# Second attention layer: denominators from a ones feature instead of count matmuls, with unread matmuls between

## What was changed

The last feature of each group of layer-two values is overwritten with ones after everything that needs the true feature has read it, so the values matmul yields the denominator as its last row. The rows of layer one are layer-normed, so the 64 features of a row sum to nearly zero, and the lost feature is minus the sum of the others: the weights that turn the accumulated rows are folded to take that into account (`fold`, 65 columns, the last one for the denominator). The last group has no `count` and no `turn_den` of its own any more; exp buffers there are released by a semaphore of the values matmuls. The core's own last feature is kept aside and put back for the residual. Sixteen unread matmuls (`keep_warm`) are put behind the values matmuls of tiles 6 to 21 of the last group. The guard of the last part is worked off at six steps per tile instead of three, and its row is spread ahead of the quad's values matmuls and copied at tile 22 instead of 24.

```diff
--- before.py
+++ after.py
@@ -74,8 +74,10 @@
     ROWS_AT, VAR_AT, KEYS_AT, LAST_KEYS_AT = 26, 3, 9, 8
     LAST_ACC_AT, LAST_DEN_AT = 2, 4
     LAST_AT = 9
-    LAST_EXP_NEG_AT, LAST_SQUARES_AT, LAST_WEIGHTS_AT = 8, 10, 14
+    LAST_EXP_NEG_AT, LAST_SQUARES_AT, LATER_WEIGHTS_AT, LAST_WEIGHTS_AT = 8, 10, 13, 14
     LAST_SUMS_AT, LAST_KEEP_SUMS_AT, LAST_TURN_AT, LAST_GUARD_AT = 12, 16, 16, 19
+    LAST_SPREAD_AT, LAST_KEEP_U_AT = 20, 22
+    WARM = range(6, 22)
 
     with ExitStack() as ctx:
         def sb(name, shape, dt):
@@ -154,6 +156,9 @@
         last_dens = sb("last_dens", [P, 4, GT], F32)
         last_stats = sb("last_stats", [P, 6, GT], F32)
         pairs_ident = sb("pairs_ident", [P, F], F32)
+        fold_ident = sb("fold_ident", [P, P], F32)
+        fold = sb("fold", [P, F + 1], F32)
+        own_last = sb("own_last", [P, GT, 1], F32)
         den_rows = sb("den_rows", [P, 1], F32)
         key_weight = sb("key_weight", [P, 1], F32)
         parts = sb("parts", [P, 4, GT], F32)
@@ -208,6 +213,12 @@
         sum_done = sem("sum_done")
         sum_kept = sem("sum_kept")
         primed = sem("primed")
+        ones_put = sem("ones_put")
+        own_last_kept = sem("own_last_kept")
+        fold_ident_made = sem("fold_ident_made")
+        fold_done = sem("fold_done")
+        fold_made = sem("fold_made")
+        spent = sem("spent")
         early_weighed = sem("early_weighed")
         early_weight_made = sem("early_weight_made")
         guard_done = sem("guard_done")
@@ -334,11 +345,11 @@
 
         def den_copy(m):
 
-            return (2, 4)[m + 1] if m <= 0 else m + 5 if m < G - 1 else (13, 15, 16)[m - G + 1]
+            return (2, 4)[m + 1] if m <= 0 else m + 5 if m < G - 1 else 13
 
         def sums_out(c):
 
-            return score[0] if c == 16 else acc[(0, 0, 1, 1, 0, 0, 1, 0, 1, 0, 1, 0, 0, 1, 1, 0)[c]]
+            return acc[(0, 0, 1, 1, 0, 0, 1, 0, 1, 0, 1, 0, 0, 1, 1)[c]]
 
         def rows_of(g):
 
@@ -350,11 +361,17 @@
 
         def turned(m):
 
-            return acc[m % 2][:, B // 2:].rearrange("p (t f) -> p t f", t=GT)
+            if m < FIRST:
+                return acc[m % 2][:, B // 2:].rearrange("p (t f) -> p t f", t=GT)
+            return folded(m)[:, :, 0:F]
+
+        def folded(m):
+
+            return acc[m % 2][:, B - GT * (F + 1):].rearrange("p (t f) -> p t f", t=GT)
 
         def turned_den(m):
 
-            return acc[m % 2][:, P:P + GT] if m < LAST else score[0][:, 0:GT]
+            return acc[m % 2][:, P:P + GT] if m < FIRST else folded(m)[:, :, F]
 
         def last_room(m):
 
@@ -559,6 +576,14 @@
                     summed(pool.tensor_tensor(tmp_b[:, :, :], values[1][:, OWN, :],
                                               over(w_all[:, 1, QUERIES, :], GT), ALU.mult),
                            rows_of(g) + 3)
+                    pool.tensor_scalar(own_last[:, :, :], values[1][:, OWN, F - 1:F], 1.0, None,
+                                       ALU.mult).then_inc(own_last_kept, 1)
+                    pool.wait_ge(own_last_kept, 1)
+                put_ones(g)
+
+            def put_ones(g):
+
+                pool.memset(values[1][:, queries_at(g), F - 1:F], 1.0).then_inc(ones_put, 1)
 
             def add_rest():
 
@@ -621,6 +646,8 @@
             take_power(1)
             normalise_last()
             add_keys(G - 1)
+            pool.wait_ge(normed, G)
+            put_ones(G - 1)
             join_keys()
             take_power(2)
 
@@ -640,7 +667,10 @@
                 act.wait_ge(filled, k + 1)
                 if k >= PROBS:
 
-                    act.wait_ge(counted, (k - PROBS) // QUADS + 1)
+                    if k - PROBS < G * T:
+                        act.wait_ge(counted, (k - PROBS) // QUADS + 1)
+                    else:
+                        act.wait_ge(spent, k - PROBS - G * T + 1)
                 n, jt = divmod(k, T)
                 nc.scalar.activation(probs[:, k % PROBS, :], score[k % BANKS][:, :], ACT.Exp,
                                      bias=d_col[:, layer_of(n), jt:jt + 1], scale=BIG
@@ -666,6 +696,11 @@
                 act.wait_ge(far_rows_turned, 1)
                 nc.scalar.copy(far_rows[:, :], acc[(NEAR - 1) % 2][0:far_rows.shape[0], 0:P]
                                ).then_inc(far_rows_kept, 1)
+
+            def keep_fold():
+                act.wait_ge(fold_done, 1)
+                nc.scalar.copy(fold[:, 0:F], acc[(NEAR - 1) % 2][:, P:P + F]
+                               ).then_inc(fold_made, 1)
 
             def keep_u(m):
 
@@ -805,7 +840,7 @@
                     keep_sums(guard=None if n in LATE else n + 1, den=n - 1)
                 if n > 0 and n in LATE and jt == KEEP_SUMS_AT:
                     keep_sums(guard=n + 1)
-                if n >= 2 and jt == (WEIGHTS_AT if n < G else LAST_WEIGHTS_AT - 1):
+                if n >= 2 and jt == (WEIGHTS_AT if n < G else LATER_WEIGHTS_AT):
                     make_weights1(n - 2)
                 if 0 < n < G and jt == CUT_AT:
                     cut(n - 1)
@@ -822,23 +857,21 @@
                         make_weights1(G - 1)
                     if jt == LAST_KEEP_SUMS_AT:
                         keep_sums(guard=LAST)
-                    if jt == SPLIT:
+                    if jt == LAST_KEEP_U_AT:
                         keep_u(LAST)
-                    if jt == SPLIT + 2:
+                    if jt == SPLIT + 3:
                         keep_acc(FIRST)
-                    if jt == SPLIT + 4:
-                        keep_sums(den=FIRST)
                     if jt == SPLIT + 7:
                         keep_sum_T()
                 if (n == NEAR - 2 or n == G - 1) and jt == due(KEEP_S_AT, n):
                     keep_s(n + 1)
                 if n == NEAR - 1 and jt == KEEP_ROWS_AT:
                     keep_far_rows()
+                    keep_fold()
                 if 0 < n < G and jt == due(KEEP_U_AT, n):
                     keep_u(n + 1)
                 exp_step(k)
             exp_parts()
-            keep_sums(den=LAST)
             keep_acc(LAST)
             exp_last(LAST)
 
@@ -1200,28 +1233,33 @@
                 dve.tensor_scalar(parts[:, 2:4, :], parts[:, 0:2, :], 0.0, None, ALU.min
                                   ).then_inc(parts_made, 1)
 
+            def own_rows_back():
+
+                dve.wait_ge(own_last_kept, 1)
+                dve.wait_ge(used, nth(FIRST))
+                step(dve.tensor_copy(values[1][:, OWN, F - 1:F], own_last[:, :, :]))
+
             def join_parts():
 
 
                 empty, den, whole, by = (last_dens[:, i, :] for i in range(4))
                 weights = [parts[:, 2 + i, :] for i in range(2)]
                 dve.wait_ge(parts_exped, 1)
-                dve.wait_ge(sums_turned, den_copy(FIRST) + 1)
+                dve.wait_ge(turn_done, nth(FIRST))
                 dve.wait_ge(sum_done, 2)
                 dve.tensor_tensor(den, turned_den(FIRST), weights[0], ALU.mult).then_inc(den_read, 1)
                 dve.wait_ge(normed, G)
-                at = step(dve.tensor_tensor(tmp_a[:, :, :], over(acc[FIRST % 2][:, P + F:2 * P], GT),
+                at = step(dve.tensor_tensor(tmp_a[:, :, :], over(acc[FIRST % 2][:, P:P + F], GT),
                                             wide(empty), ALU.mult))
                 dve.wait_ge(den_read, nth(FIRST))
                 step(dve.scalar_tensor_tensor(out=den, in0=empty, scalar=float(N), in1=den,
                                               op0=ALU.mult, op1=ALU.add))
                 dve.wait_ge(dve_step, at)
-                dve.wait_ge(turn_done, nth(FIRST))
                 for t in range(GT):
                     at = step(dve.scalar_tensor_tensor(out=tmp_a[:, t, :], in0=turned(FIRST)[:, t, :],
                                                        scalar=weights[0][:, t:t + 1],
                                                        in1=tmp_a[:, t, :], op0=ALU.mult, op1=ALU.add))
-                dve.wait_ge(sums_turned, den_copy(LAST) + 1)
+                dve.wait_ge(turn_done, nth(LAST))
                 dve.wait_ge(dve_step, at)
                 at = step(dve.tensor_tensor(whole, turned_den(LAST), weights[1], ALU.mult))
                 dve.wait_ge(dve_step, at)
@@ -1293,6 +1331,12 @@
                 dve.tensor_reduce(den_rows[:, :],
                                   ident[:, :].rearrange("p (q c) -> p c q", q=QUADS)[:, WINDOWS, :],
                                   AX.X, ALU.add).then_inc(turners_made, 1)
+                dve.wait_ge(dve_step, steps[0])
+                step(dve.tensor_copy(fold[:, F:F + 1], pairs_ident[:, F - 1:F]))
+                mine(dve.tensor_scalar(fold_ident[:, :], ident[:, :], ident[:, F - 1:F], None,
+                                       ALU.subtract))
+                dve.memset(fold_ident[:, F - 1:F], 0.0).then_inc(fold_ident_made, 1)
+                dve.memset(fold_ident[:, P - 1:P], 0.0).then_inc(fold_ident_made, 1)
 
             dve.memset(ones[:, :], 1.0).then_inc(ones_made, 1)
```

(54 more changed lines are left out.)

## What the kernel has to compute

```python
def layer0(x, entities, adj, W, a):
    scores = (x @ W @ a[:64])[:, None] + (entities @ W @ a[64:])[None, :]
    e = where(adj > 0, leaky(scores, 0.2), -9e15)
    return elu(softmax(e, axis=1) @ entities + x)
def layer1(h, adj, W, a):
    Wh = h @ W.T
    e = leaky_relu((Wh @ a[:64])[:, None] + (Wh @ a[64:])[None, :], 0.2)
    return elu(softmax(where(adj > 0, e, -9e15), axis=1) @ Wh)
x = layernorm(x + layer0(x, entities, adj, W0, a0))
x = layernorm(x + layer1(x, adj, W1, a1))      # layernorm: (x - mean) / sqrt(var + eps)
```

## Where the time went without the edit

| | |
|---|---|
| measured time, median of 3 runs | 347.26 us (346.02 to 347.32) |
| profiled execution: its time, its span on the slowest core | 345.69 us, 343.9 us |
| spans of the 8 cores | 341.4 to 343.9 us |
| TensorE matmul busy | 308.1 us, 90% |
| VectorE busy | 283.0 us, 82% |
| ScalarE busy | 223.3 us, 65% |
| GpSimd busy | 143.7 us, 42% |
| mean granted TensorE clock, of full speed | 0.965 to 0.973 |

### Its profile

One profiled execution on the slowest core, in us unless ns is written; L12 is line 12 of the kernel. 1 busy time (PEld: TensorE's weight loads), 2 busy tenths in 40 slices (PEclk: granted clock), 3 DMA queues, 4 the chain that ended last, 5 costly groups with the idle time before them and its releaser, 6 DMA issues.

```text
span 343.9 us, 5730 instructions; the slowest of 8 cores (341.4 to 343.9 us)
## 1 busy us (share of the span) xinstructions
PE 308.1 (90%) x1954; PEld 90.7 (26%) x1954; DVE 283.0 (82%) x578; ACT 223.3 (65%) x441; POOL 143.7 (42%) x205
## 2 busy tenths in 40 slices
PE   3377789968999999999999999999999999999990
PEld 2122122322222322222232222223222222422340
DVE  3698388756988899989989998998999989889725
ACT  0035259456478688768867876886798767676730
POOL 8763001401126724862672386238227830714001
PEclk9996599998999999999999999999999999999997
DMA  7999999999999999999599689920000000000000
GB/s 156 167 176 170 176 191 172 173 190 178 166 170 173 167 178 166 159 175 165 108 164 170 125 129 186 184 56 3 0 3 0 0 2 0 4 0 0 2 0 15
DMA packets 6490, 37.95 MB, mean 110 GB/s; under 512 B 746, under 2 KB 1150, under 8 KB 2238
## 3 DMA queue, kind: packets, MB, share of 16 engines
q0 software_dynamic: 4608, 33.56, 57.8%
q1 hardware_dynamic: 1854, 4.04, 5.1%
HBM read 71.01 MB, written 0.14 MB: 207 GB/s over the span
## 4 chain that ended last, share of the span: by engine, by line
PE 45%; DMA 15%; DVE 13%; issue 11%; another core or an unknown queue 7%; ACT 4%; POOL 4%; POOLq 0%; SPq 0%; ACTq 0%; DVEq 0%
PE acc L1477 21%; PE sums L1490 10%; DMA edges<-in_adj_dram 10%; DVE score L1034 9%; PE score L1459 7%; DMA x<-in_nodes_dram 6%; PE sums L1426 3%; ACT probs L645 2%; POOL values L508 2%; PE acc L1450 1%; PE acc L1511 1%; PE acc L1426 1%; POOL edges L423 1%; DVE logs L959 0%
## 5 line engine op out<-in xcount | busy, mean ns | idle before, releaser
L1034 DVE SCALAR_TENSOR_TENSOR score<-s_row,nd_col,edges 128x512 f32<-128x512 f32 x288 | 226.4, 826 | 27.7 <-ACT probs L645 24.9
L645 ACT ACTIVATE probs<-score,d_col 128x512 f32<-128x512 f32 x288 | 182.9, 689 | 62.5 <-PE score L1459 62.4
L1477 PE MATMUL acc<-probs,values 128*64 128x512 f32 x576 | 143.4, 617 | 0.0
L1490 PE MATMUL sums<-probs,den_ones 128*9 128x512 f32 x576 | 69.3, 593 | 0.0
L1459 PE MATMUL score<-u_rows,ones_b 32*128 32x512 bf16 x288 | 52.1, 391 | 7.8 <-DVE score L1034 6.0
L1477 PEld LDWEIGHTS acc<-probs,values 128*64 128x64 f32 x576 | 35.5, 138 | 59.9 <-issue 47.4
L1459 PEld LDWEIGHTS score<-u_rows,ones_b 32*128 32x128 bf16 x288 | 13.1, 91 | 83.2 <-DVE score L1034 58.8
L423 POOL DMA_DIRECT2D edges<-in_adj_dram x32 | 18.0, 576 | 23.9 <-DVE score L1034 23.1
L514 POOL TENSOR_TENSOR stats<-stats,half_neg 128x4 f32<-128x4 f32 x7 | 9.4, 1349 | 25.2 <-DVE stats L1270 25.2
L1490 PEld LDWEIGHTS sums<-probs,den_ones 128*9 128x9 f32 x576 | 11.9, 90 | 29.7 <-issue 29.5
L506 POOL TENSOR_TENSOR values<-values,x 128x256 f32<-128x256 f32 x7 | 5.1, 729 | 30.9 <-ACT values L714 30.9
(11 more groups left out here) (225 smaller groups left out, 278.5 us busy)
## 6 DMA issues: line engine op xcount, KB each, us to landing
edges<-in_adj_dram POOLq DMA_DIRECT2D x32, 1024.0 KB, 28.9
s_row<-far_rows_dram SPq DMA_DIRECT2D x5, 256.0 KB, 5.8
values<-in_entities_dram SPq DMA_DIRECT2D x1, 1024.0 KB, 7.9
x<-in_nodes_dram SPq DMA_DIRECT2D x1, 640.0 KB, 18.9
nodes_T_sb<-in_nodes_T_dram SPq DMA_DIRECT2D x3, 128.0 KB, 12.2
x<-in_nodes_dram SPq DMA_DIRECT2D x1, 256.0 KB, 12.1
x<-in_nodes_dram SPq DMA_DIRECT2D x1, 128.0 KB, 19.1
out_dram<-values SPq DMA_DIRECT2D x1, 128.0 KB, 1.7
```

The source lines that it names most:

```text
L645: nc.scalar.activation(probs[:, k % PROBS, :], score[k % BANKS][:, :], ACT.Exp, bias=d_col[:, layer_of(n), jt:jt + 1], scale=BIG).then_inc ...
L1034: dve.scalar_tensor_tensor(out=score[k % BANKS][:, :], in0=s_row[:, n % 2, :], scalar=nd8_col[:, layer_of(n), jt:jt + 1], in1=edges[:, edg ...
L1477: ins = pe.matmul(acc[m % 2][h:h + HALF, :], values[layer_of(n)][:, jt, :], probs[:, k % PROBS, :], start=k < first_step(m) + 2, stop=k >= ...
L1490: last = pe.matmul(sums[q * QUAD:q * QUAD + WINDOWS + 1, :], den_ones[:, :], probs[:, (b * QUADS + q) % PROBS, :], start=b * QUADS == firs ...
```

## On the chip

The edit cost 1.3% of the run time.

The kernel became slower: 352.6 us, median of 4 runs (350.71 to 352.8), against 347.29 us (346.02 to 347.65) before. The ratio is 1.0129, with a 95% interval of 1.0082 to 1.0176. The forecast of 342.0 us (339.8 to 344.8) was on the wrong side. Medians are of all runs, ratios of the fast ones alone, so that a ratio is not the quotient of the medians beside it.

A forecast was written before the change was run, and what follows sets the result against it. Forecast: VectorE's scores pace tiles 6 to 21 of the last group, a full TensorE queue the stretch behind tile 21; -6.5 + 1.1 - 0.2 + 0.3 = -5.3 us gives 342.0 us, range 339.8 to 344.8.

The forecast's parts named there:

- sixteen unread matmuls cost about 4 us, 0.25 us each: Beside tiles 6 to 21 of the last group: added TensorE work of about 4 us, where VectorE then sets the pace.
- 6.5 us earlier for the last values matmul: Last group, after about 296 us: removing counts and denominator turnings brings its end forward by about 6.5 us together.
- its last score, which the forecast put near 322.5 us: Last group: VectorE's last score would come near 322.5 us, early enough.
- a quad of counts takes TensorE 1.05 us: Last group: each removed quad of counts frees 1.05 us of TensorE; eight quads, 8.4 us.
- The rival through the clock: Behind tile 21, TensorE granted 1.2 GHz for the last 15 us: about 349 us; any slower kernel was given 0.04.
- The tail, +1.1 - 0.2 us: Kernel end: five small VectorE operations stand behind the last turn, +1.1 us; denominators no longer hold it up, 0.2 us.
- Ones and folded weights, at most 0.3 us: Ones written by GpSimd and the folded weights: an added cost of at most 0.3 us.

## Looking back

### Why the prediction was wrong

**The main cause.** The change puts sixteen unread matmuls, each 128 columns wide, between values matmuls that are 64 columns wide and otherwise run two at a time. Each one separates its neighbours: a tile costs TensorE 1.32 us instead of 0.47 us, 16 x 0.85 = 13.6 us. Of the 0.85 us, 0.53 us is the lost overlap (a tile that runs alone takes 1.00 us, 319.86 to 320.86 us), and 0.32 us the unread matmul with the way back to the next tile (320.86 to 321.18 us). Against that stand the 8.4 us of counts that the change removes and the 1.05 us of the first part's turned denominators: about 4 us more of TensorE's work. Without the unread matmuls the kernel took 346.5 us instead of 352.6 us, ratio 0.9953 instead of 1.0129; with the same matmuls made 64 columns wide in the same places it took 346.35 and 347.82 us. The width is what makes them dear.

In time, as against work, the traces give it from the start of the last group's first values matmul to the end of its last, on cores with the clock at 1.00 from 305 us to there:

| kernel | us, first to last values matmul |
|---|---|
| before | 34.5 (all eight cores) |
| after | 37.9 (six cores) |
| after, with the unread matmuls 64 columns wide (same half) | 31.4 (two cores) |
| after, without them, and the order of a quad 0, 2, 1, 3 | 31.2 (two cores) |

By the last row the rest of the change was worth 3.3 us, and the sixteen unread matmuls cost 6.7 us. The end of the kernel costs another 0.8 us on every core.

**The step that failed: sixteen unread matmuls cost about 4 us, 0.25 us each, all beside tiles 6 to 21, where VectorE sets the pace and hides them.** The price came from score fills that follow one another. It is right for an unread matmul among its like: behind the quad each took 0.24 us, and a second one in the same gap 0.22 us. It left out what the matmul does to its neighbours. The rows of the kernel before held the clue: eight records of 0.61 us mean in 1.94 us, so the four tiles overlapped, and a matmul put between them could cost that overlap. VectorE did not set the pace either: from 318 to 330 us it was busy 5.74 of 12 us in the changed kernel, TensorE 11.54 us. Even by the forecast's own prices four tiles would have kept TensorE busy for 1.94 + 4 x 0.25 + 0.8 = 3.7 us, more than the 3.3 us it gave VectorE.

What the Trainium skill's page TensorEngine Tiling (Array Packing), Key Properties, states is that tiles of the array execute independently, and that changing the tiling mode, not just the tile, drains TensorE. The trace agrees: 64-column matmuls between 64-column ones left the quad at 2.31 us, and 128-column ones made it 5.29 us. Whether it is the change of mode that waits, or only that a full-width matmul needs both halves free, no run here tells apart. By an estimate from the rows above either is small: of the 0.32 us from an unread matmul to the next tile 0.22 us is its own length, which leaves 0.10 us a gap.

**The second step that failed: 6.5 us earlier for the last values matmul.** With the overlap kept and the clock held it was 3.3 us. The forecast read its limit from 290 to 305 us and from 318 to 330 us and left out the stretch between, in which VectorE was nearly as full as TensorE before the change (columns: stretch, length, busy us and instructions of TensorE, its weight loads, VectorE, ScalarE and GpSimd, granted clock, DMA share, GB/s):

```profile
305.00:318.00 13.00, 11.92 (x68) 3.29 (x62) 11.55 (x31) 9.35 (x23) 5.71 (x6) 1.00 0.00 0
```

Without the unread matmuls VectorE was busy 11.5 us there on every core, and its last score, which the forecast put near 322.5 us, came hardly sooner: 25.6 us behind the start of the group's values matmuls on the two cores with full clock (order 0, 2, 1, 3; 324.2 us on one of them) instead of 26.0 us. What was gained came behind that score. So TensorE was the tighter engine only there, and of some 9.5 us of its work taken out about a third became time. That a quad of counts takes TensorE 1.05 us was right.

**The clock took more of the gain.** The kernel without unread matmuls was 0.5% faster than before, not the 1.5% of the forecast. All its eight cores have a stretch between 305 and 330 us below 1.00, and four tiles at the lower level (1.2 of 2.4 GHz) took 3.68 us instead of 1.94 us. The last group's values matmuls took 31.3 us on core 0 of that run and 33.4 us on core 5.

**The rival through the clock** (TensorE granted 1.2 GHz behind tile 21, for the last 15 us, 349 us) came about in small. In the changed kernel every core keeps 1.00 from 305 to 330 us. Behind that two cores fall for a few us, and one of them is the slowest, core 7, whose windows of the changed kernel are (columns as above):

```profile
330.00:334.00 4.00, 2.76 (x20) 1.34 (x18) 2.23 (x10) 2.80 (x5) 0.00 (x0) 1.00 0.00 0
334.00:338.00 4.00, 4.00 (x16) 0.98 (x12) 0.00 (x0) 0.88 (x4) 0.00 (x0) 0.58 0.00 0
```

and whose quad in its timeline is

```profile
333.45 3.21 PE L1527 MATMUL acc<-probs,values 128*64 128x512 f32 x8
```

Its span is 351.0 us where core 5's is 347.7 us: four tiles took 1.27 us more than the 1.94 us of full clock, and its last group 39.5 us in all instead of 37.9 us. It had also come to the last group 1.6 us later than core 5. The price that the clock adds to the slowest core lies on top of the main cause, and does not explain the other cores.

With the unread matmuls between the tiles the clock stood at 1.00 from 305 to 330 us on all eight cores, as it had with the counts before the change; with them taken out it did so on none. Sixteen matmuls nobody reads were not enough by themselves: behind the quads they left six of eight cores at 0.79 to 0.83 in 318 to 326 us, and 64 columns wide they left all eight at 0.85 to 0.87 in 305 to 318 us in the one run, five at 0.87 to 0.96 in the other. The Trainium skill's page TensorE: Matmul & The Clock Gate, What's actually happening, says that the default state is throttled and activity releases it; with one full-width unread matmul per gap, or two, the trace agrees. They paid for it with more time than the clock gives back: 6.7 us against the 2.1 us between core 5 (33.4 us) of the run without them and a core with full clock.

**The tail, +1.1 - 0.2 us: right.** From the end of the last values matmul to VectorE's weighing of the turned rows 2.97 us passed instead of 2.16 us, +0.8 us, as the denominators now come with the turn and five small operations (338.49 to 339.60 us) stand behind it. **Ones and folded weights, at most 0.3 us: not seen.** The last group's first values matmuls on core 5 even started a little earlier.

**What stays open.** Which of two things makes a full-width matmul wait, as said above, and what decides on which cores the clock falls: without unread matmuls none of eight stayed at 1.00 from 305 to 330 us in one kernel, and two of eight in the other (order 0, 2, 1, 3).

### What to carry to other kernels

Before an instruction is put into a gap of TensorE's order, look whether its neighbours overlap: if a group's busy time is much less than its count times its mean, they do, and a matmul of another width between them costs the overlap, not its own length. Matmuls that only keep the clock up cost little behind a group of narrow ones (0.24 us each here) or in their width (0.11 us), but in neither form did they hold the clock on every core here; only the dear form did. What they cost has to be weighed against the clock rows of a run without them. A price taken from instructions that follow their like holds among their like. And when work is taken off one engine, look in every stretch at how full the next one is.

### What the runs showed of the hardware that was not expected

- A 128-column bf16 matmul of 512 columns between two 64-column fp32 values matmuls cost 0.85 us; a second one in the same gap 0.22 us; four behind the quad 0.24 us each.
- Two values matmuls of different halves ran side by side with a 64-column matmul between them in the program, in either half, and with the order of halves 0, 0, 1, 1 as with 0, 1, 0, 1: 1.88 us for four at 320.14 us against 1.87 us. The records there start in pairs 13 to 14 ns apart. What lets the second half's matmul start ahead of one that stands before it was not tried.
- In the kernel without unread matmuls TensorE was busy 9.0 to 10.8 of 13 us in 305 to 318 us, with a granted clock between 0.75 and 1.00; in the kernel after 11.4 to 12.0 us, and in the kernel before 11.7 to 11.9 us, both at 1.00 on every core.
